# A decoder layer on one core: another plan for the small fillers, and weight splits two heads ahead

## The chip, the cores and the metric

The kernel runs on one core of a Trainium2 chip. Five engines work on their own instruction streams, each strictly in its written order, and meet only at semaphores: TensorE (PE, matmuls and transposes), VectorE (DVE), ScalarE (ACT), GpSimd (POOL) and SyncE (SP, which issues the large DMAs). The metric is the time of the execution on the device in microseconds.

## What is computed

One post-norm decoder layer in float32 on x of 4 x 256 x 256 (four batches, 256 tokens, 256 channels), cut to what matters:

```python
q, k, v = (x @ Wq), (x @ Wk), (x @ Wv)          # 16 heads of 128
q, k = rmsnorm(q, q_rms_w), rmsnorm(k, k_rms_w)
scores = einsum(q, k) / sqrt(128) - dist * slope[h]    # causal
y = rmsnorm(softmax(scores) @ v, subln_w)
x = layernorm(x + y @ Wproj)
query, key = ctx @ Wq2.T + bq, ctx @ Wk2.T + bk        # cross attention from ctx_1024
x = layernorm(x + x @ softmax(query @ key.T).T)
gate, up = sigmoid(bitlinear(x, w_gate)), bitlinear(x, w_up)
x = layernorm(x + bitlinear(gate * up, w_down))        # weights rounded to -1, 0, 1 times a scale
```

## The kernel before, in words

The loop of every engine runs over steps n = 0 to 79. A step is software-pipelined: head n of the 64 (4 batches x 16 heads) is projected to q, k and v, head n-1 has its q and k transposed and its scores made, head n-2 its probabilities transposed and multiplied by v, head n-3 its output transposed, head n-4 is projected to the output. "Live" stages fall away at both ends. Between them a step has two slots for a small piece of other work of PE, `filler(n, "a")` ahead of the projection of tile 1 and `filler(n, "b")` behind the product with v. `filler_plan` (L46) says which piece is in which slot. The names there: XW and CT transpose the cross-attention weights and the context, CQ and CK make queries and keys, EN the energies, AT transposes the attention, XT transposes x of a later batch, WS sums the weight magnitudes, FF transposes one of twelve pieces of feed-forward weights. The entries of `tail` are the second and third sub-layer of each batch. Who reads a filler's result does so in `consume` (L604 on ACT, L864 on DVE): XW, CT, CK, AT, XT, FF on ACT, and CQ, WS, the maximum of EN and the low part of XT on DVE. `exponentials` (ACT) and `norm_cross` (DVE) follow EN, and AT's transposes wait for `norm_cross`.

The heads of a step are normalised per tile of 128 tokens (t = 0 and 1) in a round trip: PE's projection `qkv(t, n)`, ACT's `squares`, DVE's `sums`, POOL's power `qk_pow(t, n)` (L376), DVE's `norm(t, n)`. `norm(0, n)` is the first that PE's next step needs, `norm(1, n)` stands at the beginning of DVE's step n+1, and PE transposes both at L533. ACT's copies qT and kT (L690, L691) follow these transposes.

The projection weights are split in a high and a low part of reduced float32, once for each of the 16 heads in the first batch: `w_hi` (L583, ACT) converts, `split_lo` (L354, POOL, three pieces) subtracts. Heads 0 and 1 are made ahead of the loop. From then on ACT's step n calls `w_hi(n + 2)` behind `squares(1, n)`, and POOL's step n calls `split_lo(n + 1, ...)`: piece 0 ahead of `qk_pow(0, n)`, pieces 1 and 2 behind it. `split_lo` waits for the semaphore `w_hi_split` at piece 0. SyncE loads a head's raw weights when the split of the head four before it is done, and stores the split heads for the later batches.

Of the kernel before, what the change touches and what calls it, by code (L numbers as in the profile page):

```python
# [38 lines left out]
BANK = 512  # L39


FF_PLACES = ((6, "a"), (7, "a"), (8, "b"), (9, "a"), (10, "a"), (11, "a"), (12, "a"), (13, "a"), (14, "a"), (15, "a"),
             (16, "a"), (17, "a"))


def filler_plan(batches, heads):  # L46
    plan = [(0, "a", "XW", 0), (0, "b", "CT", 0), (1, "a", "CT", 1), (1, "b", "CQ", 0), (2, "a", "CK", 0),
# [3 lines left out]
    plan += [(n, slot, "FF", i) for i, (n, slot) in enumerate(FF_PLACES)]  # L51
    tail = [(1, "a", "X", 0), (1, "b", "M", 0), (2, "a", "X", 1), (2, "b", "M", 1), (3, "b", "Q", 0),
# [3 lines left out]
    for b in range(batches):  # L56
        plan += [(heads * (b + 1) + 4 + s, slot, kind, 2 * b + t) for s, slot, kind, t in tail]
    spare = (7, 0, 1, 2, 3, 5)
    used = dict.fromkeys(spare, 0)
    table, late = {}, 0  # L60
    for k, (n, slot, kind, arg) in enumerate(sorted(plan)):
        bank = 7
        if n > heads * batches + 4:
            bank = spare[late % len(spare)]
            late += 1
        table[n, slot] = (kind, arg, k, bank, used[bank])
        used[bank] += 1
    return table


def decoder_kernel(nc, x, ctx_in, wq, wk, wv, wproj, q_rms, k_rms, subln, xwq, xbq, xwk, xbk,
# [3 lines left out]
    H = wq.shape[1] // D  # L75
# [12 lines left out]
    LEAD = 2  # L88
# [5 lines left out]
    PLAN = filler_plan(B, H)  # L94
# [3 lines left out]
    with ctx:  # L98
# [232 lines left out]
        def _(pool):  # L331
# [49 lines left out]
            for n in range(LAST):  # L381
                live = [k <= n < STEPS + k for k in range(5)]
                b, s = (n - 4) // H - 1, (n - 4) % H
                if live[3]:
                    pool.wait_ge(s_ssy, n - 2)
                    wait(pool, s_yn, n - 3)
                    pool.tensor_tensor(y_rstd[:], y_sum[:], minus_half[:], ALU.pow).then_inc(s_ry, 1)  # L387
                if LEAD <= n + 1 < H:
                    split_lo(n + 1, 0)
                if live[0]:  # L390
                    qk_pow(0, n)
                if LEAD <= n + 1 < H:
# [19 lines left out]
        def _(pe):  # L412
# [110 lines left out]
            for n in range(LAST):  # L523
# [25 lines left out]
                if live[2]:  # L549
# [3 lines left out]
                    pe.matmul(ps_y[:, 0, :], pT[:, 0:P], v[:, 0, :], start=True, stop=True)  # L553
                    pe.matmul(ps_y[:, 1, :], pT[:, P:2 * P], v[:, 0, :], start=True, stop=False)  # L554
                    pe.matmul(ps_y[:, 1, :], pT[:, 2 * P:3 * P], v[:, 1, :], start=False, stop=True).then_inc(s_y, 1)  # L555
                filler(n, "b")
                if live[3]:
                    pe.wait_ge(s_yn, n - 2)
                    pe.wait_ge(s_pT, min(n - 1, STEPS))
# [4 lines left out]
                if live[4]:  # L564
                    m = n - 4
                    b, h = m // H, m % H
                    pe.wait_ge(s_yT, m + 1)
                    if h == 0:
                        wait(pe, s_res, TT * b)
                    if b == 0 and h % 4 == 0:  # L570
                        pe.wait_ge(s_wp[h // 4], 16)
                    for t in range(TT):
                        last = pe.matmul(ps_o[:, t, :], yT[:, m % 3, t * P:(t + 1) * P], wp[:, h, :],  # L573
                                         start=(h == 0 and t == 0), stop=(h == H - 1), skip_group_check=True)
                    last.then_inc(s_pj, 1)


        @block.scalar
        def _(act):
# [9 lines left out]

            act.wait_ge(s_xT, 1)  # L590
            act.copy(xT_hi[:, :, 0:T], ps[:, 0, :].rearrange("p (k t) -> p k t", k=KC)).then_inc(s_xhi, 1)
            for h in range(LEAD):
                w_hi(h)

            def exponentials(b, bank):
                act.wait_ge(s_xmax, b + 1)
# [75 lines left out]
            for n in range(LAST):  # L672
# [17 lines left out]
                    act.activation(qT[:], ps_qT, ACT.Copy, scale=qk_scale)  # L690
                    act.activation(kT[:], ps_kT, ACT.Copy, scale=1.0 / SLOPE[(n - 1) % H]).then_inc(s_qkT, 1)  # L691
                consume(n, "a")
                if (n - 1, "b") in PLAN and PLAN[n - 1, "b"][0] == "EN":
                    exponentials(PLAN[n - 1, "b"][1], PLAN[n - 1, "b"][3])
                if live[0]:
                    squares(1, n)
                if n < H - LEAD:
                    w_hi(n + LEAD)
                if 2 <= n < 5:
                    sum_ff(n + 1)  # L700
                if b >= 0 and s == 7:
# [10 lines left out]
        def _(dve):  # L712
# [180 lines left out]
            for n in range(LAST):  # L893
# [2 lines left out]
                if b < 0:  # L896
                    s = -1
                A, A2 = 2 * b, 2 * b + 1
                ff = [m for m, _ in FF_PLACES]
                if live[1]:  # L900
                    norm(1, n - 1)
                if live[3]:
# [2 lines left out]
                    dve.tensor_reduce(y_sum[:], sqy[:], AX.X, ALU.add).then_inc(s_ssy, 1)  # L905

                consume(n - 1, "b")
                if n in ff:
                    quantise_ff(ff.index(n))
                if (n - 2, "b") in PLAN and PLAN[n - 2, "b"][0] == "EN":  # L910
                    norm_cross(PLAN[n - 2, "b"][1])
                if s == 0:
                    residual0(A)
                if s == 1:
# [40 lines left out]

                if 1 <= n < 4:
                    sum_ff(n - 1)
                if n + 1 in ff:
                    scale_ff(ff.index(n + 1))
                    unround_ff(ff.index(n + 1))  # L960
                if s == 0:
                    normed(0, A, x1[:, 0])
                if s == 2:
# [38 lines left out]
```

## Time and profile before

| | us |
|---|---|
| median of the runs | 435.63 |
| all runs | 435.37 to 435.67 |
| the profiled execution, time | 435.63 |
| the profiled execution, span | 433.8 |

The time of the profiled execution is 1.83 us longer than its span. The rows below are of that execution. In a timeline row the first number is the start in us from the start of the span, the second the length; equal neighbours on an engine are drawn together with their count. An instruction may start before its neighbour is done, so lengths overlap by a little and the distance of two starts is the better measure of what one costs its engine. Brackets tell how long the engine was idle just before and on whom it waited.

### The profile page before, as it was taken

The numbers are of one execution on the slowest core, as the hardware profiler recorded it, in microseconds if no ns is written. First come the engines' busy times: TensorE is split into PE (matmuls) and PEld (weight loads), VectorE is DVE, ScalarE is ACT, GpSimd is POOL, SyncE is SP. The second block draws the span as 40 slices with busy tenths as digits, with TensorE's granted clock in tenths as the row PEclk, the third lists the DMA queues.
The fourth block names the chain that finished last, engine by engine and source line by source line (L and its number), as shares of the span: only waits on it lengthen the run. The fifth ranks groups of instructions, "written<-read, shape, count | busy, mean of one in ns | idle before, by whom it ended". The sixth has DMA issues, their size and how long they took to land.

```text
span 433.8 us, 9089 instructions
## 1 busy us (share of the span) xinstructions
PE 400.5 (92%) x2602; PEld 367.1 (85%) x2612; DVE 320.2 (74%) x1002; ACT 268.3 (62%) x752; POOL 189.6 (44%) x298
## 2 busy tenths in 40 slices
PE   3999999999999999999999999999999999995562
PEld 3789999999989899999999898999999899983321
DVE  2688887877587778877687778976687888774573
ACT  3698787766556657666665567666665667752150
POOL 2667778864334433344354333443354324442101
PEclk9999999999999999999999999999999999999585
DMA  7999546364022443243024234332033442000000
GB/s 212 335 334 349 197 177 228 124 244 195 2 73 81 140 147 122 97 147 99 0 75 137 89 142 145 124 107 87 2 104 117 146 146 75 2 25 0 0 2 24
DMA packets 28737, 52.62 MB, mean 121 GB/s; under 512 B 2577, under 2 KB 22289, under 8 KB 28689
## 3 DMA queue, kind: packets, MB, share of 16 engines
q1 hardware_dynamic: 27968, 52.04, 35.2%
q8 instruction: 22, 0.36, 0.3%
q14 instruction: 27, 0.21, 0.1%
q10 hardware_dynamic: 720, 0.00, 0.1%
HBM read 41.55 MB, written 10.49 MB: 120 GB/s over the span
## 4 chain that ended last, share of the span: by engine, by line
PE 86%; DVE 7%; ACT 3%; issue 3%; DMA 1%; POOL 0%; SPq 0%; POOLq 0%; DVEq 0%; ACTq 0%
PE ps L519 30%; PE ps L573 12%; PE ps L533 6%; PE ps L548 6%; PE ps L539 5%; PE ps L562 3%; PE ps L553 3%; PE ps L547 3%; PE ps L555 3%; PE ps L554 3%; PE ps L492 3%; PE ps L480 2%; PE ps L501 2%; PE ps L497 1%; DMA w_raw<-in_L_attn_Wv 1%
## 5 line engine op out<-in xcount | busy, mean ns | idle before, releaser
L519 PE MATMUL ps<-w_hl,xT_hi 128*128 128x384 f32 x512 | 151.0, 376 | 2.8 <-DVE w_hl L738 2.8
L379 POOL TENSOR_TENSOR qk_rstd<-qk_sum,minus_half 128x2 f32<-128x2 f32 x128 | 92.8, 725 | 135.8 <-DVE qk_sum L757 135.3
L757 DVE TENSOR_REDUCE qk_sum<-sq 128x2 f32<-128x258 f32 x128 | 53.9, 421 | 67.4 <-ACT sq L660 66.9
L660 ACT ACTIVATE sq<-ps 128x256 f32<-128x256 f32 x128 | 49.4, 386 | 82.3 <-PE ps L519 81.5
L519 PEld LDWEIGHTS ps<-w_hl,xT_hi 128*128 128x128 f32 x512 | 91.8, 191 | 9.1 <-issue 4.2
L519 PE MATMUL ps<-w_hl,xT_lo 128*128 128x384 f32 x256 | 86.9, 340 | 0.0
L387 POOL TENSOR_TENSOR y_rstd<-y_sum,minus_half 128x2 f32<-128x2 f32 x64 | 48.2, 752 | 71.2 <-DVE y_sum L905 71.2
L573 PE MATMUL ps<-wp,yT 128*128 128x256 f32 x256 | 65.7, 380 | 0.0
L751 DVE TENSOR_TENSOR qk_n<-ps,qk_rstd 128x256 f32<-128x256 f32 x128 | 54.2, 423 | 11.5 <-POOL qk_rstd L379 9.1
L708 ACT ACTIVATE sqy<-ps 128x258 f32<-128x258 f32 x64 | 24.8, 388 | 39.3 <-PE ps L555 38.9
L519 PEld LDWEIGHTS ps<-w_hl,xT_lo 128*128 128x128 f32 x256 | 48.4, 189 | 0.0
L573 PEld LDWEIGHTS ps<-wp,yT 128*128 128x128 f32 x256 | 43.7, 190 | 3.4
L533 PE MATMUL ps<-ident,qk_n 128*128 128x128 f32 x256 | 38.6, 273 | 1.7 <-issue 1.1
L548 PE MATMUL ps<-kT,qT 128*128 128x256 f32 x128 | 38.2, 380 | 0.0
L533 PEld LDWEIGHTS ps<-ident,qk_n 128*128 128x128 f32 x256 | 31.1, 140 | 5.8 <-issue 3.9
L931 DVE COPY pT<-ps 128x384 f32<-128x384 f32 x64 | 35.1, 548 | 0.2
L664 ACT COPY v_sb<-ps 128x128 f32<-128x128 f32 x128 | 33.9, 265 | 0.0
L539 PE MATMUL ps<-ident,prob 128*128 128x128 f32 x192 | 31.6, 273 | 0.7 <-ACT yT L684 0.5
L679 ACT ACTIVATE prob<-score,neg_max 128x256 f32<-128x256 f32 x64 | 32.0, 500 | 0.0
L690 ACT ACTIVATE qT<-ps,vecs 128x256 f32<-128x256 f32 x64 | 30.7, 480 | 1.5 <-PE ps L533 1.5
L684 ACT ACTIVATE yT<-ps,vecs 128x256 f32<-128x256 f32 x64 | 30.2, 472 | 2.0 <-PE ps L562 1.9
L360 POOL TENSOR_TENSOR w_hl<-w_raw,w_hl 128x256 fp32r<-128x256 f32 x42 | 30.5, 740 | 0.0
(127 smaller groups left out, 752.4 us busy)
## 6 DMA issues: line engine op xcount, KB each, us to landing
w_hl<-w_store SPq DMA_DIRECT2D x36, 768.0 KB, 4.3
w_store<-w_hl SPq DMA_DIRECT2D x12, 768.0 KB, 3.9
w_raw<-in_L_attn_Wq SPq DMA_DIRECT2D x16, 128.0 KB, 3.3
w_raw<-in_L_attn_Wk SPq DMA_DIRECT2D x16, 128.0 KB, 3.5
w_raw<-in_L_attn_Wv SPq DMA_DIRECT2D x16, 128.0 KB, 4.0
wp<-in_L_attn_Wproj SPq DMA_DIRECT2D x4, 512.0 KB, 7.4
ff_raw<-in_L_ffn_w_gate SPq DMA_DIRECT2D x1, 1024.0 KB, 6.0
ff_raw<-in_L_ffn_w_up SPq DMA_DIRECT2D x1, 1024.0 KB, 9.1
```

The costliest lines, as they stand in the source:

```text
L379: pool.tensor_tensor(qk_rstd[:, t, :], qk_sum[:, t, :], minus_half[:], ALU.pow).then_inc(s_rs[t], 1)
L387: pool.tensor_tensor(y_rstd[:], y_sum[:], minus_half[:], ALU.pow).then_inc(s_ry, 1)
L519: last = pe.matmul(ps[:, t, 0:3 * D], xa[:, k, tok], w_hl[:, place(h), wa, k * 3 * D:(k + 1) * 3 * D], start=(i == 0), stop=(i == len(part ...
L533: last = pe.transpose(dst[:, t * P:(t + 1) * P], qk_n[:, t, a, :], ident[:])
L539: last = pe.transpose(ps_pT[:, i * P:(i + 1) * P], prob[:, i * P:(i + 1) * P], ident[:])
L548: pe.matmul(ps_s[:, S1], qT[:, P:T], kT[:], start=True, stop=True).then_inc(s_s, 1)
L573: last = pe.matmul(ps_o[:, t, :], yT[:, m % 3, t * P:(t + 1) * P], wp[:, h, :], start=(h == 0 and t == 0), stop=(h == H - 1), skip_group_c ...
L660: act.activation(sq[:, t, :, 0:D], ps[:, t, 0:2 * D].rearrange("p (a d) -> p a d", a=2), ACT.Square).then_inc(s_sq[t], 1)
L664: act.copy(v_sb[:, n % 3, t, 0:D], ps[:, t, 2 * D:3 * D]).then_inc(s_v[t], 1)
L751: dve.tensor_tensor(qk_n[:, t], ps[:, t, 0:2 * D].rearrange("p (a d) -> p a d", a=2), r, ALU.mult).then_inc(s_qkn[t], 1)
L757: dve.tensor_reduce(qk_sum[:, t, :], sq[:, t], AX.X, ALU.add).then_inc(s_ss[t], 1)
L931: dve.tensor_copy(pT[:], ps_pT).then_inc(s_pT, 1)
```

## The change

Three things are edited. The plan of fillers is another one: the cross-attention pieces of all batches and the transposes of x stand in slots "a" up to step 15, one kind behind the other, and the twelve FF pieces in slots "b" of steps 6 to 17. Slot "b" itself moves on PE from behind the product with v to behind the output projection. With it DVE's work for FF is laid out anew: `scale_ff` at the end of the step before, `unround_ff` early and `quantise_ff` late in the step. What follows EN moves up: `exponentials` runs in the same step as the energies, behind `squares(1, n)`, and `norm_cross` in the next. Last, the splits: ACT's `w_hi(n + 2)` stands ahead of `squares(1, n)`, and POOL subtracts head n+2 in step n, no longer head n+1.

```diff
 def filler_plan(batches, heads):
-    plan = [(0, "a", "XW", 0), (0, "b", "CT", 0), (1, "a", "CT", 1), (1, "b", "CQ", 0), (2, "a", "CK", 0),
-            (3, "b", "EN", 0), (5, "a", "WS", 0), (5, "b", "AT", 0), (7, "b", "EN", 1), (9, "b", "AT", 1),
-            (11, "b", "XT", 1), (16, "b", "CQ", 1), (17, "b", "CK", 1), (18, "b", "EN", 2), (19, "b", "XT", 2),
-            (20, "b", "AT", 2), (31, "b", "EN", 3), (33, "b", "AT", 3), (34, "b", "XT", 3)]
-    plan += [(n, slot, "FF", i) for i, (n, slot) in enumerate(FF_PLACES)]
+    plan = [(1, "a", "XW", 0), (1, "b", "CT", 0), (2, "a", "CT", 1), (2, "b", "CQ", 0), (3, "a", "CK", 0),
+            (4, "a", "EN", 0), (4, "b", "WS", 0), (5, "a", "AT", 0), (5, "b", "XT", 1), (6, "a", "EN", 1),
+            (7, "a", "AT", 1), (8, "a", "CQ", 1), (9, "a", "CK", 1), (10, "a", "EN", 2), (11, "a", "AT", 2),
+            (12, "a", "EN", 3), (13, "a", "AT", 3), (14, "a", "XT", 2), (15, "a", "XT", 3)]
+    plan += [(FF_STEP + i, "b", "FF", i) for i in range(12)]
...
-                if LEAD <= n + 1 < H:
-                    split_lo(n + 1, 0)
+                if n < H - LEAD:
+                    split_lo(n + LEAD, 0)
                 if live[0]:
                     qk_pow(0, n)
-                if LEAD <= n + 1 < H:
-                    split_lo(n + 1, 1)
-                    split_lo(n + 1, 2)
+                if n < H - LEAD:
+                    split_lo(n + LEAD, 1)
+                    split_lo(n + LEAD, 2)
...
-                filler(n, "b")
...
                     last.then_inc(s_pj, 1)
+                filler(n, "b")
...
                 consume(n, "a")
-                if (n - 1, "b") in PLAN and PLAN[n - 1, "b"][0] == "EN":
-                    exponentials(PLAN[n - 1, "b"][1], PLAN[n - 1, "b"][3])
+                if n < H - LEAD:
+                    w_hi(n + LEAD)
                 if live[0]:
                     squares(1, n)
-                if n < H - LEAD:
-                    w_hi(n + LEAD)
+                if (n, "a") in PLAN and PLAN[n, "a"][0] == "EN":
+                    exponentials(PLAN[n, "a"][1], PLAN[n, "a"][3])
...
                 consume(n - 1, "b")
-                if n in ff:
-                    quantise_ff(ff.index(n))
-                if (n - 2, "b") in PLAN and PLAN[n - 2, "b"][0] == "EN":
-                    norm_cross(PLAN[n - 2, "b"][1])
+                if 0 <= ff < 12:
+                    unround_ff(ff)
+                if (n - 1, "a") in PLAN and PLAN[n - 1, "a"][0] == "EN":
+                    norm_cross(PLAN[n - 1, "a"][1])
...
                 consume(n, "a")
+                if 0 <= ff < 12:
+                    quantise_ff(ff)
...
-                if n + 1 in ff:
-                    scale_ff(ff.index(n + 1))
-                    unround_ff(ff.index(n + 1))
+                if 0 <= ff + 1 < 12:
+                    scale_ff(ff + 1)
```

The rows below print an engine's instructions in their order, with the semaphores that they wait for; behind the change all lines of the code stand one to three lines earlier or later.

POOL, the first instructions of the loop, before (L379 is the power, L360 the subtraction of a piece):

```order
L379 TENSOR_TENSOR qk_rstd<-qk_sum,minus_half 128x2 [waits sums_tile0_done]
L379 TENSOR_TENSOR qk_rstd<-qk_sum,minus_half 128x2 [waits sums_tile1_done]
L360 TENSOR_TENSOR w_hl<-w_raw,w_hl 128x256 [waits w_hi_split]
L379 TENSOR_TENSOR qk_rstd<-qk_sum,minus_half 128x2 [waits qk_tile0_normed,sums_tile0_done]
L360 TENSOR_TENSOR w_hl<-w_raw,w_hl 128x256 x2
```

and with the change:

```order
L359 TENSOR_TENSOR w_hl<-w_raw,w_hl 128x256 [waits w_hi_split]
L378 TENSOR_TENSOR qk_rstd<-qk_sum,minus_half 128x2 [waits sums_tile0_done]
L359 TENSOR_TENSOR w_hl<-w_raw,w_hl 128x256 x2
L378 TENSOR_TENSOR qk_rstd<-qk_sum,minus_half 128x2 [waits sums_tile1_done]
L359 TENSOR_TENSOR w_hl<-w_raw,w_hl 128x256 [waits w_hi_split]
```

The first head to be subtracted, head 2, has moved from step 1 to step 0, ahead of both powers.

ACT, the middle of step 7, from the squares of tile 0 to the conversion, before:

```order
L660 ACTIVATE sq<-ps 128x2x128 [waits sums_tile0_done,qkv_tile0_done]
L664 COPY v_sb<-ps 128x128 [waits y_done]
L690 ACTIVATE qT<-ps,vecs 128x256 [waits scores_done,qk_turned]
L691 ACTIVATE kT<-ps 128x256
L631 COPY wgT<-ps 128x2x2x128 [waits filler_filled]
L660 ACTIVATE sq<-ps 128x2x128 [waits sums_tile1_done,qkv_tile1_done]
L664 COPY v_sb<-ps 128x128
L588 CAST w_hl<-w_raw 128x768 [waits qkv_tile1_done,w_ring1_stored,w_raw1_loaded]
```

and with the change:

```order
L659 ACTIVATE sq<-ps 128x2x128 [waits sums_tile0_done,qkv_tile0_done]
L663 COPY v_sb<-ps 128x128 [waits y_done]
L689 ACTIVATE qT<-ps,vecs 128x256 [waits scores_done,qk_turned]
L690 ACTIVATE kT<-ps 128x256
L621 COPY attn<-ps 128x512 [waits filler_filled]
L587 CAST w_hl<-w_raw 128x768 [waits qkv_tile1_done,w_ring1_stored,w_raw1_loaded]
L659 ACTIVATE sq<-ps 128x2x128 [waits sums_tile1_done,qkv_tile1_done]
L663 COPY v_sb<-ps 128x128
```

The conversion (CAST) has passed the squares of tile 1 and stands behind the copy of an AT filler.

DVE, the beginning of step 7 with the change (L750 is norm, L904 y_sum, L779 unround_ff, the next two are norm_cross):

```order
L750 TENSOR_TENSOR qk_n<-ps,qk_rstd 128x256 [waits qk_turned,v_tile1_copied,rstd_tile1_done]
L904 TENSOR_REDUCE y_sum<-sqy 128x2 [waits y_rstd_done,y_squared]
L779 TENSOR_SCALAR ff_round<-ff_round 128x512 [waits ff_rounded]
L762 RECIPROCAL attn_sum<-attn_sum 128x2 [waits filler_bank7_read]
L763 TENSOR_TENSOR attn_raw<-attn_raw,attn_sum 128x512 [waits dve_own_order]
```

Before, `norm_cross` of batch 1 stood in step 9 like this, and AT took the slot behind the product with v in that step; now AT stands ahead of the projection of tile 1 in step 7.

## Rows read from the trace of the kernel before

**Rows 1.** Page: PE's busy time and slices, and POOL's subtractions (count, busy, mean ns).

```profile
PE 400.5 (92%) x2602; PEld 367.1 (85%) x2612; DVE 320.2 (74%) x1002; ACT 268.3 (62%) x752; POOL 189.6 (44%) x298
...
PE   3999999999999999999999999999999999995562
...
L360 POOL TENSOR_TENSOR w_hl<-w_raw,w_hl 128x256 fp32r<-128x256 f32 x42 | 30.5, 740 | 0.0
```

**Rows 2.** Timeline of PE: L533 opens steps 1, 14, 21, 31, 35 and 36.

```profile
8.75 0.52 PE L519 MATMUL ps<-w_hl,xT_lo 128*128 128x384 f32 x1
...
14.41 0.63 PE L533 MATMUL ps<-ident,qk_n 128*128 128x128 f32 x4 [0.61 <-DVE qk_n L751]
...
60.51 0.39 PE L471 MATMUL ps<-ident,ff_q 128*128 128x128 bf16 x4
...
88.39 0.60 PE L533 MATMUL ps<-ident,qk_n 128*128 128x128 f32 x4
...
130.78 0.60 PE L533 MATMUL ps<-ident,qk_n 128*128 128x128 f32 x4
...
193.38 0.60 PE L533 MATMUL ps<-ident,qk_n 128*128 128x128 f32 x4
...
216.24 0.60 PE L533 MATMUL ps<-ident,qk_n 128*128 128x128 f32 x4
...
221.50 0.60 PE L533 MATMUL ps<-ident,qk_n 128*128 128x128 f32 x4
```

**Rows 3.** Timeline of POOL, its block in step 4.

```profile
31.61 0.74 POOL L360 TENSOR_TENSOR w_hl<-w_raw,w_hl 128x256 fp32r<-128x256 f32 x1
32.31 0.69 POOL L379 TENSOR_TENSOR qk_rstd<-qk_sum,minus_half 128x2 f32<-128x2 f32 x1
32.96 1.42 POOL L360 TENSOR_TENSOR w_hl<-w_raw,w_hl 128x256 fp32r<-128x256 f32 x2
34.34 0.69 POOL L379 TENSOR_TENSOR qk_rstd<-qk_sum,minus_half 128x2 f32<-128x2 f32 x1
```

**Rows 4.** Timelines of ACT and DVE: the conversion, qT and kT, and two norms.

```profile
22.88 0.85 ACT L588 CAST w_hl<-w_raw 128x768 fp32r<-128x768 f32 x1
...
26.07 0.47 ACT L690 ACTIVATE qT<-ps,vecs 128x256 f32<-128x256 f32 x1
26.44 0.38 ACT L691 ACTIVATE kT<-ps 128x256 f32<-128x256 f32 x1
...
24.89 0.41 DVE L751 TENSOR_TENSOR qk_n<-ps,qk_rstd 128x256 f32<-128x256 f32 x1
...
35.06 0.42 DVE L751 TENSOR_TENSOR qk_n<-ps,qk_rstd 128x256 f32<-128x256 f32 x1 [0.71 <-POOL qk_rstd L379]
```

**Rows 5.** Timelines of ACT and DVE: what consumes fillers, and the feed-forward weights.

```profile
21.41 0.69 ACT L619 ACTIVATE cross<-ps,vecs 128x512 f32<-128x512 f32 x1 [0.44 <-PE ps L446]
...
17.91 1.21 DVE L731 TENSOR_REDUCE w_sum<-ff_raw 128x1 f32<-128x1024 f32 x1
...
30.80 0.68 DVE L882 TENSOR_REDUCE neg_xmax<-ps 128x2 f32<-128x512 f32 x1
...
38.50 0.15 DVE L874 TENSOR_REDUCE w_total<-ps 128x3 f32<-128x6 f32 x1
...
39.53 0.39 DVE L757 TENSOR_REDUCE qk_sum<-sq 128x2 f32<-128x258 f32 x1
...
59.26 0.42 DVE L786 TENSOR_SCALAR ff_q<-ff_round 128x512 bf16<-128x512 f32 x1
59.59 0.16 DVE L763 RECIPROCAL attn_sum<-attn_sum 128x2 f32<-128x2 f32 x1
59.79 0.69 DVE L764 TENSOR_TENSOR attn_raw<-attn_raw,attn_sum 128x512 f32<-128x512 f32 x1
```

**Rows 6.** Windows: length, busy time of PE, PEld, DVE, ACT, POOL, then PE's clock.

```profile
126.00:128.00 2.00, 1.40 (x11) 1.00 (x10) 1.82 (x5) 0.54 (x2) 1.16 (x3) 1.00 0.36 66
...
390.00:395.00 5.00, 3.82 (x25) 2.87 (x23) 2.20 (x8) 2.18 (x6) 0.69 (x1) 1.00 0.00 0
```

More of the change, by code:

```diff
@@ L39 @@
 BANK = 512
-FF_PLACES = ((6, "a"), (7, "a"), (8, "b"), (9, "a"), (10, "a"), (11, "a"), (12, "a"), (13, "a"), (14, "a"), (15, "a"),
-             (16, "a"), (17, "a"))
+FF_STEP = 6
 def filler_plan(batches, heads):
-    plan = [(0, "a", "XW", 0), (0, "b", "CT", 0), (1, "a", "CT", 1), (1, "b", "CQ", 0), (2, "a", "CK", 0),
[3 rows of a table removed]
-    plan += [(n, slot, "FF", i) for i, (n, slot) in enumerate(FF_PLACES)]
+    plan = [(1, "a", "XW", 0), (1, "b", "CT", 0), (2, "a", "CT", 1), (2, "b", "CQ", 0), (3, "a", "CK", 0),
[3 rows of a table added]
+    plan += [(FF_STEP + i, "b", "FF", i) for i in range(12)]
     tail = [(1, "a", "X", 0), (1, "b", "M", 0), (2, "a", "X", 1), (2, "b", "M", 1), (3, "b", "Q", 0),
@@ L591, in _ @@
             act.copy(xT_hi[:, :, 0:T], ps[:, 0, :].rearrange("p (k t) -> p k t", k=KC)).then_inc(s_xhi, 1)
-            for h in range(LEAD):
-                w_hi(h)
+            w_hi(0)
+            w_hi(1)
             def exponentials(b, bank):
@@ L898, in _ @@
                 A, A2 = 2 * b, 2 * b + 1
-                ff = [m for m, _ in FF_PLACES]
+                ff = n - FF_STEP
                 if live[1]:
```

## The prediction

> **What bounds the kernel now.** I read the page first: TensorE (PE) is busy 92% of the span, and its slices stand at 9 from the second one to the tail [rows 1]. The large waits in the list of waits belong to the other engines, which are early. So the length of a step is PE's own work. The timeline of PE gives it: a step without filler lasts 221.50 - 216.24 = 5.26 us [rows 2], and the thirteen steps 1 to 13 last 88.39 - 14.41 = 73.98 us, from the first transpose of step 1 to that of step 14 [rows 2], 5.69 each. Any loop of waits through the other engines that is longer than this becomes the new bound. I then looked for such loops where the change moves instructions: the splitting of the projection weights, which runs in steps 0 to 13.
>
> **The loop that the change closes.** Before, ScalarE (ACT) converts the high part of head n+2 at the end of step n, and GpSimd (POOL) subtracts the low part of it a step later: POOL never waits for a conversion. In the changed kernel POOL subtracts head n+2 in the same step n, ahead of its power for tile 0 (qk_pow(0, n)). It cannot start before ACT's conversion of step n. That stands on ACT behind the copies of qT and kT, and those wait for PE's transposes of qk_n, which wait for norm(1, n-1), which waits for POOL's last power of step n-1. So POOL's block of a step starts only when a round trip over DVE, PE and ACT has ended:
>
> - norm starts 0.03 after the power (35.03 to 35.06, [rows 3, 4]) and takes 0.42: 0.45 us.
> - From its end (24.89 + 0.41 = 25.30) to the start of the qT copy at 26.07, over four transposes on PE: 0.77 [rows 4].
> - qT starts to kT starts 0.37, kT itself takes 0.38, of which some 0.12 overlaps the next instruction: 0.63 [rows 4].
> - The conversion takes 0.85 [rows 4], and 0.05 passes to POOL.
> - POOL's block is subtraction, power, two subtractions, power: 34.34 + 0.69 - 31.61 = 3.42 us [rows 3]. Nothing of it is new, it only starts later and all in one piece.
>
> Sum: 0.45 + 0.77 + 0.63 + 0.85 + 0.05 + 3.42 = 6.17. The 42 subtractions average 0.74 [rows 1] where this block has 0.71, so 6.3 us is my value; its bounds are 6.1 and 6.5. It is longer than PE's 5.26 plus any one small filler, so PE, which never waited, now waits in each of these steps, mostly ahead of the transposes of qk_n.
>
> **What lengthens single steps of that loop.** The new plan puts the cross-attention fillers into slot "a", and what consumes them stands inside the loop: ACT's copies are ahead of its conversion, DVE's work between norm(0, n) and sums(1, n) is ahead of POOL's last power.
>
> - ACT copies: XW (step 1) +0.3; CT (step 2) +0.6; CK (steps 3 and 9) +1.1 each, as ACT waits 0.44 for the matmul and then needs 0.69 [rows 5].
> - Energies (EN, steps 6, 10, 12): the maximum takes 0.68 and quantise_ff 0.42 [rows 5]; sums(1, n) is then late for POOL, about +0.6. Step 4 has no quantising: +0.1. CQ (step 8): the same place, +0.65.
> - AT (steps 7, 11, 13). Its transposes wait for norm_cross, which now runs in the very step that transposes, behind norm, y_sum and unround_ff. From the start of norm: 0.33 + 0.33 + 0.34, reciprocal and product 0.20 + 0.69 [rows 5], 0.11 to PE, 0.66 to ACT, copy 0.47, makes 3.13, where the conversion stands at 0.42 + 0.77 + 0.63 = 1.82 otherwise: +1.3 each. In step 5 the weight scales (39.53 - 38.50 = 1.03 us, [rows 5]) come into that row of DVE work, but unround_ff doesn't: +2.0.
> - Steps 1 to 3: DVE's sum of absolute weights takes 1.21 [rows 5] and stands ahead of norm(1): about +0.3 each (bounds 0 and 1.2).
>
> That is 0.6 + 0.9 + 1.4 + 0.1 + 2.0 + 0.6 + 1.3 + 0.65 + 1.1 + 0.6 + 1.3 + 0.6 + 1.3 = 12.45 us for steps 1 to 13. With 13 x 6.3 = 81.9 they last 94.35, against 73.98: **+20.4**. Ahead of them, in step 0, POOL's power now waits for a conversion (0.85) and a subtraction (0.7) that were not ahead of it, less 0.3 in which it idled anyway: **+1.3**.
>
> **What comes back.** PE's work is the same in total, so fillers that leave later steps shorten them by all they cost. Steps 14 to 20 lasted 130.78 - 88.39 = 42.39 [rows 2]. Afterwards they are 7 x 5.27 = 36.9, plus four FF fillers and two XT. Four FF transposes are busy 0.39 [rows 2], with their neighbours overlapped some 0.23 of step; an XT with four float32 transposes some 0.5. Together 38.85: **-3.5**. A part of this is no PE work at all: in 126 to 128 us PE was busy 1.40 of 2.00 [rows 6], since DVE did norm_cross, x_lo and the first residual in one step; two of the three leave it. Another 0.35 of late start in step 21 goes with it. Steps 31 to 34 last 216.24 - 193.38 = 22.86 [rows 2], with EN, AT and XT of batch 3; without them 4 x 5.27 = 21.08: **-1.8**.
>
> Edits with one answer: filler "b" behind the projection and the earlier splits and stores on SyncE give slack where nothing waits. Weight loads come earlier or at the same time relative to their use. The tail behind step 64 isn't touched.
>
> Sum: 20.4 + 1.3 - 3.5 - 0.35 - 1.8 = +16.0. The profiled execution has a span of 433.8 and a time of 435.63, which is also the median of the runs. 433.8 + 16.0 = 449.8; with the 1.83 around the span 451.6.
>
> **The clock.** With this loop PE is busy about 5.7 of 7.3 us, 78%. In 390 to 395 us it was busy 3.82 of 5.00, 76%, at a granted clock of 1.00 (2.4 GHz) [rows 6]. So I leave the clock at its upper level. The Trainium skill, "TensorE: Matmul & The Clock Gate", section "A second HAM failure mode: psum-queue depth-cycling", tells of a kernel in which short idle pieces between groups of matmuls made the clock go back and forth. By that rule the first 14 steps could run at 1.2 GHz; the rows speak against it. A little of it is in my range: before 11 us a matmul of 384 columns takes 0.52 [rows 2], longer than later, and if PE's new idle time in step 0 keeps it at that pace for a step or two, 2 to 4 us are added.
>
> **The rivals.**
> - *The loop closes, but its side terms are hidden.* If the fillers' consumers fall into time in which the loop waits anyway, it is 13 x 6.3 - 73.98 + 1.3 - 5.7 = +3.5, 439.1 us. For it: three of them are on DVE, which has free time. Against: each was followed in program order to the instruction that waits. Chance 0.09.
> - *Faster: the conversion is never late.* If ACT reached the conversion before POOL wanted it, PE would stay the bound, the fillers would only change place, and the stall near 127 us with the late start behind it (about 1.2) would go: 434.4. The point from which it decides is a loop below 5.3 us plus the fillers of the step. Against it: POOL's block alone is 3.42, and 1.85 for the way there is less than norm and the two copies with their handovers take. Chance 0.05.
> - *The clock falls in the first 14 steps.* PE's 5.7 of work would be 11.4 at 1.2 GHz, 4.1 over the loop, times 13: about +53, near 505. Chance 0.04.
>
> **How the numbers follow.** Forecast 451.6, chance 0.82. The base of the loop is uncertain by 0.15 to 0.2 in 13 steps (2 to 3 us), the side terms by about 4 in all, step 0 and a slow start by up to 4 upward. That gives 443 to 459 for the forecast. The first rival lies just below, at 439 to 443; leaving it and the other two out leaves no more than 2 in 10, so this is also the range. A difference of 0.2% (0.9 us) is about what a measurement can tell from no change. Faster by more: 0.05; within: 0.02; slower: 0.93.
>
> **What would show it.** In the profile after, the transposes of qk_n must wait for DVE's qk_n in steps 1 to 14, POOL's w_hl subtractions must be released by ACT's conversion, and steps 4 to 13 must last 6.3 to 8.3 us, with AT steps about 1.3 over plain ones and none at 5.5. The first transpose of step 14 should come near 110 us instead of 88.39. Steps 16 to 19 should be 5.5 and 5.3, and the rest of the kernel as before. If POOL's subtraction waits for nothing, the loop doesn't exist and the prediction falls; if the steps stand at 6.3 throughout, the first rival holds; if matmuls of 384 columns take 0.5 behind 15 us, the clock has done it.

## The result and the profile after

| | before | after |
|---|---|---|
| median of the runs (without the profiled execution), us | 435.56 | 455.63 |
| all runs, us | 435.37 to 435.67 | 453.67 to 457.16 |
| the profiled execution, time / span, us | 435.63 / 433.8 | 455.92 / 454.1 |

The ratio is 1.0459, with a 95% interval of 1.0417 to 1.0501: 4.6% slower. Forecast were 451.6 us, in a range of 443 to 459.

The page after: busy times, slices, and POOL's subtractions and the power, where [rows 1] had no idle time ahead of the subtractions.

```profile
PE 408.9 (90%) x2602; PEld 366.2 (81%) x2612; DVE 320.5 (71%) x1002; ACT 268.7 (59%) x752; POOL 190.1 (42%) x298
...
PE   3787999888999999999999999999999999997462
...
L359 POOL TENSOR_TENSOR w_hl<-w_raw,w_hl 128x256 fp32r<-128x256 f32 x42 | 30.7, 746 | 38.5 <-ACT w_hl L587 38.5
```

The instructions are the same 9089, and DVE, ACT and POOL are busy for as long as before. PE's slices fall to 7 and 8 in the first quarter. POOL idles 38.5 us ahead of its subtractions, and all of it ends with ACT's conversion at L587. It had been 0.0. (9.3 of it are in step 0, where POOL has nothing else to do. Idle time of POOL is no loss by itself; whether it costs is what the experiments ask.) The list of waits up to 125 us has this wait first, and DVE's norm behind it:

```profile
POOL w_hl L359 <- ACT w_hl L587: 38.5, 14, 9.3
DVE qk_n L750 <- POOL qk_rstd L378: 35.1, 17, 3.3
```

The timeline of PE gives the lengths of steps; L532 opens steps 1, 14, 21, 31 and 35, as L533 did in [rows 2]:

```profile
16.74 1.07 PE L532 MATMUL ps<-ident,qk_n 128*128 128x128 f32 x4
...
115.01 0.63 PE L532 MATMUL ps<-ident,qk_n 128*128 128x128 f32 x4 [0.23 <-issue]
...
154.36 0.60 PE L532 MATMUL ps<-ident,qk_n 128*128 128x128 f32 x4
...
216.60 0.60 PE L532 MATMUL ps<-ident,qk_n 128*128 128x128 f32 x4
...
237.70 0.60 PE L532 MATMUL ps<-ident,qk_n 128*128 128x128 f32 x4
```

| stretch | before | forecast | after | difference |
|---|---|---|---|---|
| to the first transpose of step 1 | 14.41 | 15.7 | 16.74 | +2.33 |
| steps 1 to 13 | 73.98 | 94.35 | 98.27 | +24.29 |
| steps 14 to 20 | 42.39 | 38.85 | 39.35 | -3.04 |
| step 21 | 6.72 | 6.37 | 6.37 | -0.35 |
| steps 31 to 34 | 22.86 | 21.08 | 21.10 | -1.76 |

Steps 22 to 30 are together equal within 0.01 us. That sums to +21.5. The span grew by 20.3: the stretch behind the last step's transposes, 454.1 - 408.75 = 45.35, is 1.1 shorter than the 433.8 - 387.31 = 46.49 of before. Its instructions are the same in both. The last section shows that its length differs between executions, so the 1.1 us is not an effect of the change.

One turn of the loop, step 7 (a step with AT and FF), read across the engines from the timelines of DVE, PE, ACT and POOL. It answers to [rows 3], [rows 4] and [rows 5]:

```profile
60.76 0.42 DVE L750 TENSOR_TENSOR qk_n<-ps,qk_rstd 128x256 f32<-128x256 f32 x1
...
61.10 0.41 DVE L904 TENSOR_REDUCE y_sum<-sqy 128x2 f32<-128x258 f32 x1
...
61.43 0.42 DVE L779 TENSOR_SCALAR ff_round<-ff_round 128x512 f32<-128x512 f32 x1
...
61.76 0.16 DVE L762 RECIPROCAL attn_sum<-attn_sum 128x2 f32<-128x2 f32 x1
...
61.95 0.69 DVE L763 TENSOR_TENSOR attn_raw<-attn_raw,attn_sum 128x512 f32<-128x512 f32 x1
...
62.79 0.63 PE L462 MATMUL ps<-ident,attn_raw 128*128 128x128 f32 x4 [0.16 <-DVE attn_raw L763]
...
63.46 0.59 ACT L621 COPY attn<-ps 128x512 f32<-128x512 f32 x1 [0.41 <-PE ps L462]
63.94 0.84 ACT L587 CAST w_hl<-w_raw 128x768 fp32r<-128x768 f32 x1
...
64.86 0.73 POOL L359 TENSOR_TENSOR w_hl<-w_raw,w_hl 128x256 fp32r<-128x256 f32 x1 [2.46 <-ACT w_hl L587]
...
65.54 0.69 POOL L378 TENSOR_TENSOR qk_rstd<-qk_sum,minus_half 128x2 f32<-128x2 f32 x1
...
66.19 1.60 POOL L359 TENSOR_TENSOR w_hl<-w_raw,w_hl 128x256 fp32r<-128x256 f32 x2
...
67.75 0.77 POOL L378 TENSOR_TENSOR qk_rstd<-qk_sum,minus_half 128x2 f32<-128x2 f32 x1
...
68.55 0.42 DVE L750 TENSOR_TENSOR qk_n<-ps,qk_rstd 128x256 f32<-128x256 f32 x1
```

From norm to norm it is 68.55 - 60.76 = 7.79 us. Each line is released by the one above it, or follows it on its own engine. The bracket at 64.86 is POOL's wait for the conversion, the one at 63.46 shows that ACT idled 0.41 for AT, so here the path goes over norm_cross and not over qT and kT. POOL's block is 67.75 + 0.77 - 64.86 = 3.66, where the forecast had 3.42.

### The profile page after: what moved, and what is told of

The parts are those of the page before. It is cut to its first block, busy times and chain, and to the rows that moved or that the text cites. A ratio compares the mean times of both kernels' runs of the same rounds, so it can differ in the third digit from the quotient of the medians.

```text
span 454.1 us, 9089 instructions
## 1 busy us (share of the span) xinstructions
PE 408.9 (90%) x2602; PEld 366.2 (81%) x2612; DVE 320.5 (71%) x1002; ACT 268.7 (59%) x752; POOL 190.1 (42%) x298
## 4 chain that ended last, share of the span: by engine, by line
PE 68%; issue 11%; POOL 10%; DVE 6%; ACT 2%; SPq 1%; DMA 1%; POOLq 0%; DVEq 0%; ACTq 0%
PE ps L518 23%; PE ps L571 10%; PE ps L532 5%; PE ps L547 5%; PE ps L538 4%; POOL qk_rstd L378 4%; POOL w_hl L359 4%; PE ps L491 3%; PE ps L552 3%; PE ps L554 3%; PE ps L553 3%; PE ps L546 3%; PE ps L560 2%; POOL y_rstd L386 2%; PE ps L500 2%
## 5 line engine op out<-in xcount | busy, mean ns | idle before, releaser
L750 DVE TENSOR_TENSOR qk_n<-ps,qk_rstd 128x256 f32<-128x256 f32 x128 | 54.2, 424 | 42.7 <-POOL qk_rstd L378 40.1
L359 POOL TENSOR_TENSOR w_hl<-w_raw,w_hl 128x256 fp32r<-128x256 f32 x42 | 30.7, 746 | 38.5 <-ACT w_hl L587 38.5
L532 PE MATMUL ps<-ident,qk_n 128*128 128x128 f32 x256 | 39.3, 276 | 5.0 <-issue 4.9
L532 PEld LDWEIGHTS ps<-ident,qk_n 128*128 128x128 f32 x256 | 30.4, 141 | 11.9 <-issue 10.1
L547 PE MATMUL ps<-kT,qT 128*128 128x256 f32 x128 | 38.5, 382 | 0.0
L677 ACT ACTIVATE prob<-score,neg_max 128x128 f32<-128x128 f32 x64 | 25.5, 398 | 20.9 <-DVE neg_max L954 20.9
```

What stands on the lines that cost most here:

```text
L359: pool.tensor_tensor(w_hl[:, place(h), 1, cols], raw, w_hl[:, place(h), 0, cols].bitcast(F32), ALU.subtract).then_inc(s_lo, 1)
L532: last = pe.transpose(dst[:, t * P:(t + 1) * P], qk_n[:, t, a, :], ident[:])
L547: pe.matmul(ps_s[:, S1], qT[:, P:T], kT[:], start=True, stop=True).then_inc(s_s, 1)
L750: dve.tensor_tensor(qk_n[:, t], ps[:, t, 0:2 * D].rearrange("p (a d) -> p a d", a=2), r, ALU.mult).then_inc(s_qkn[t], 1)
```

## The experiments

The lengths of single steps, in us, from the timelines of PE, for all kernels but e7 and e8, which have parts of their own below:

| step (slot a) | before | after | e1 | e2 | e3 | e4 | e5 | e6 | e9 | e10 |
|---|---|---|---|---|---|---|---|---|---|---|
| 4 (EN, b: WS) | 5.38 | 8.23 | 6.99 | 7.09 | 8.23 | 7.21 | 7.31 | 6.91 | 8.63 | 8.23 |
| 5 (AT) | 6.18 | 7.02 | 6.13 | 7.22 | 6.40 | 6.19 | 8.57 | 6.28 | 7.01 | 7.92 |
| 6 (EN) | 5.54 | 7.12 | 6.42 | 6.97 | 7.13 | 6.47 | 6.31 | 6.63 | 7.13 | 7.13 |
| 7 (AT) | 6.44 | 7.80 | 6.00 | 6.92 | 6.80 | 6.77 | 7.48 | 6.28 | 7.79 | 7.45 |
| 8 (CQ) | 5.50 | 7.47 | 6.40 | 7.35 | 7.47 | 6.47 | 7.14 | 6.43 | 7.96 | 7.47 |
| 9 (CK) | 6.00 | 7.96 | 6.40 | 6.92 | 6.82 | 6.84 | 7.95 | 6.80 | 8.44 | 7.95 |
| 10 (EN) | 5.54 | 7.46 | 6.42 | 6.92 | 7.46 | 6.47 | 7.49 | 6.44 | 7.97 | 7.47 |
| 11 (AT) | 6.00 | 7.79 | 5.99 | 6.91 | 6.80 | 6.77 | 7.78 | 6.58 | 7.93 | 7.45 |

(The fillers in brackets are those of the changed kernel; before and e2 have FF in most of these slots.)

### e1: POOL one head behind again

```diff
-                if n < H - LEAD:
-                    split_lo(n + LEAD, 0)
+                if LEAD <= n + 1 < H:
+                    split_lo(n + 1, 0)
```

(and likewise for pieces 1 and 2)

> The changed kernel with POOL's subtractions put back one step (head n+1 in step n, as before); the new filler plan and ACT's early conversion stay. Theory (the loop conversion, subtraction, power, norm, transposes, copies bounds steps 1 to 13): the loop is open, PE is the bound again, first transpose of step 14 near 93 us (88.4 plus 4.3 of PE work moved in), the whole 434 to 438 us. Rival (the new filler plan and its waits make the steps long): 448 to 456 us, steps 1 to 13 still above 6.5 us.

Measured: 435.26 us, ratio to before 0.9996 (0.9979 to 1.0013). Steps 1 and 14 in the timeline of PE of e1:

```profile
14.65 0.63 PE L532 MATMUL ps<-ident,qk_n 128*128 128x128 f32 x4 [0.79 <-DVE qk_n L750]
...
95.05 0.60 PE L532 MATMUL ps<-ident,qk_n 128*128 128x128 f32 x4
```

The whole 20 us are gone with this one edit, so the wait of POOL for the same step's conversion is necessary to the loss. Step 14 begins 2 us later than I expected: 80.4 us for steps 1 to 13 against 78.3 of PE's work. Three idle times of PE make it up: 1.21 and 0.66 us ahead of the transposes of steps 2 and 4, and 0.34 ahead of WS in step 4.

### e2: the loop alone, in the kernel before

```diff
+                if n < H - LEAD:
+                    w_hi(n + LEAD)
                 if live[0]:
                     squares(1, n)
-                if n < H - LEAD:
-                    w_hi(n + LEAD)
```

and POOL's three subtractions for head n + LEAD, as in the change.

> The kernel before with only the two edits of the split: ACT converts head n+2 ahead of squares(1, n), POOL subtracts it in the same step. Theory: steps 1 to 13 last about 6.3 us plus what ACT copies in slot a (about 0.47 for each FF piece, 0.9 for the exponentials that stand ahead), 89 us together against 74, and step 0 2.3 more: 450 to 455 us. Rival (filler plan is the cause): 435 to 437 us.

Measured: 454.41 us, ratio 1.0440 (1.0399 to 1.0480). Steps 1 and 14 in its timeline of PE:

```profile
16.88 0.98 PE L533 MATMUL ps<-ident,qk_n 128*128 128x128 f32 x4
...
110.27 0.63 PE L533 MATMUL ps<-ident,qk_n 128*128 128x128 f32 x4 [0.93 <-issue]
```

The two edits of the split are also sufficient: with the old plan of fillers they cost 18.8 us (454.41 against the 435.62 of before beside them). A step with nothing but FF lasts 6.92 here, which is the loop's 6.3 and ACT's FF copy of 0.47 with 0.15 left over. Steps 1 to 13 last 93.39 us, 4 more than I had summed. A part of this is the clock: in step 2, which lasts 9.01 us, it fell (the columns are length, busy time of PE, PEld, DVE, ACT, POOL, then the clock, as in [rows 6]):

```profile
26.00:28.00 2.00, 2.00 (x5) 1.13 (x4) 0.31 (x1) 0.55 (x1) 0.00 (x0) 0.53 1.17 314
```

The step with the same filler (CK) in the changed kernel, step 3, has 7.86, so some 1.2 us of the profiled execution's loss is estimated to be the clock's.

### e3 and e4: the conversion ahead of the filler's copy, and ahead of qT

```diff
-                consume(n, "a")
                 if n < H - LEAD:
                     w_hi(n + LEAD)
+                consume(n, "a")
```

> The changed kernel with ACT's conversion ahead of the copy of slot a's filler, behind qT and kT. Theory: ACT's copies and the AT chain (norm_cross, transposes, copy) leave the loop, DVE's maxima stay in it; steps with XW, CT, CK and AT shorten by 0.3 to 1.3 us, together 7 to 9: 446 to 449 us. Rival (AT's and FF's waits on PE itself set these steps): 453 to 457 us.

Measured: 448.96 us, ratio 1.0309 (1.0268 to 1.0350). AT steps fall by 1.0 and CK by 1.14, EN and CQ steps stay (7.13, 7.47, 7.46), as they must if DVE's maxima hold those. Together steps 1 to 13 lose 6.97 us, the lower end of what was expected.

In e4 the same three lines stand directly behind `squares(0, n)`.

> The changed kernel with ACT's conversion directly behind squares(0, n), ahead of qT and kT; POOL is as in the changed kernel. Theory: the loop no longer passes over norm(1), PE's transposes and the two copies; what is left (power 0, norm 0, projection, squares 0, conversion, subtraction) is about 4.5 us, under PE's own work: 435 to 441 us. Rival (it is POOL's same-step subtraction as such, wherever the conversion stands): 452 to 457 us.

Measured: 440.58 us, ratio 1.0121 (1.0102 to 1.0140). POOL still subtracts in the same step. In steps 6 to 13 it now waits 0.7 to 1.1 us for the conversion, and most of the loss is gone, so what costs is not the same step as such but the way over norm(1), PE's transposes and qT and kT. In e4 the timelines of POOL, DVE and PE at the end of step 9 read:

```profile
69.62 0.69 POOL L378 TENSOR_TENSOR qk_rstd<-qk_sum,minus_half 128x2 f32<-128x2 f32 x1
...
72.63 0.42 DVE L750 TENSOR_TENSOR qk_n<-ps,qk_rstd 128x256 f32<-128x256 f32 x1
...
73.84 0.60 PE L532 MATMUL ps<-ident,qk_n 128*128 128x128 f32 x4
```

norm(1) is done at 73.05 and PE takes its result 0.8 us later: it is no longer what PE waits for.

### e5: the weight scales and FF later

```diff
-            (4, "a", "EN", 0), (4, "b", "WS", 0), (5, "a", "AT", 0), (5, "b", "XT", 1), (6, "a", "EN", 1),
+            (4, "a", "EN", 0), (4, "b", "XT", 1), (5, "a", "AT", 0), (5, "b", "WS", 0), (6, "a", "EN", 1),
...
-FF_STEP = 6
+FF_STEP = 8
```

> The changed kernel with WS in slot b of step 5 and XT of batch 1 in slot b of step 4 (swapped), and the twelve FF pieces from step 8 on, not from step 6. Read by steps. Theory, term by term: step 4 no longer holds PE for ACT's last sum of weights and falls from 8.2 to about 6.6 us; step 6 (energies without quantise_ff) falls from 7.1 to about 6.6, step 7 (AT without unround_ff ahead of norm_cross and without FF's quantising) from 7.8 to about 7.3; steps 18 and 19 grow by 0.23 each. Whole: 453 to 454.5 us against 455.6. Rival (steps 4 to 7 are set by the split loop alone, 6.3 us plus copies): steps 6 and 7 stay within 0.1 us.

Measured: 454.93 us, ratio 1.0480 (1.0442 to 1.0518). Step 6 falls by 0.8, step 7 by 0.3, steps 18 and 19 grow by 0.27: as expected, the rival's 0.1 is excluded. The whole is just above what was expected, and steps 4 and 5 are a miss. Together they are 15.88 against 15.25. Timelines of ACT and DVE of e5:

```profile
44.63 1.06 ACT L653 ACTIVATE attn<-ff_raw 128x1024 f32<-128x1024 f32 x1
...
46.09 0.42 DVE L904 TENSOR_REDUCE y_sum<-sqy 128x2 f32<-128x258 f32 x1 [0.85 <-ACT sqy L707]
...
47.25 0.69 DVE L723 TENSOR_TENSOR xT_lo<-ps,xT_hi 128x512 fp32r<-128x512 f32 x1 [0.74 <-ACT xT_hi L624]
...
47.86 0.15 DVE L762 RECIPROCAL attn_sum<-attn_sum 128x2 f32<-128x2 f32 x1
```

In step 4 ACT's exponentials and its last sum of weights stand ahead of the squares of y, and DVE's y_sum waits for these. That alone is not new: in the changed kernel y_sum waits 0.84 us and starts at 45.95. New is XT's low part (xT_lo), which now stands between y_sum and norm_cross (L762), waits 0.74 us for XT's conversion on ACT and takes 0.69. norm_cross starts at 47.86, where the changed kernel has 46.87, while PE is 0.8 us earlier and so waits for it ahead of AT. So what step 4 gave back was lost in step 5. No run moves WS without XT.

### e6: POOL's power for tile 0 first

```diff
-                if n < H - LEAD:
-                    split_lo(n + LEAD, 0)
                 if live[0]:
                     qk_pow(0, n)
+                if n < H - LEAD:
+                    split_lo(n + LEAD, 0)
```

> The changed kernel with POOL's power for tile 0 ahead of piece 0 of the subtraction; all else as changed. Theory: only power 1 is still behind the three subtractions, the loop loses one power and the handover (6.2 to 5.6 us), norm(0, n) is early again, and DVE's maxima no longer delay power 1. Plain and EN steps come near PE's own work (6.3 to 6.5), AT steps near 7.1, step 0 loses 1.5: 442 to 447 us. Rival (the order of POOL inside the step does not matter, only that it waits for the same step's conversion): 453 to 456 us.

Measured: 440.81 us, ratio 1.0154 (1.0124 to 1.0184), better than I expected. From step 6 on EN steps are at 6.4 to 6.6, and AT steps at 6.3 to 6.6, not at 7.1. Order inside POOL's step decides some two thirds of the loss. Steps 1 and 14 in its timeline of PE:

```profile
15.54 0.63 PE L532 MATMUL ps<-ident,qk_n 128*128 128x128 f32 x4 [1.91 <-DVE qk_n L750]
...
99.78 0.41 PE L532 MATMUL ps<-ident,qk_n 128*128 128x128 f32 x2
```

### e7: all of the split as before

e1, and ACT's conversion behind `squares(1, n)` again.

> The changed kernel with all of the split as before: conversion behind squares(1, n), POOL one head behind. What is left is the new filler plan. Theory: 1.2 us of stall near step 20 are gained and small new waits (AT for norm_cross, FF for the exponentials) take some of it back: 433.5 to 436 us, no difference to before that is clear. Rival (the new plan alone costs): above 438.

Measured: 436.05 us, ratio 1.0038 (1.0016 to 1.0061). That is 0.4% slower than before, with the interval above 1, where I expected no clear difference: with the loop open, the new plan of fillers does not gain, it costs a little. The profiled execution shows it ahead of the last stretch: the last transposes start at 388.67, against 387.31 before (and 388.46 in e1). Its step 4 lasts 8.05 us (ACT's last sum of weights again, PE waits 1.0 us for it), where e1 has 6.99, while steps 20 and 21 are 1.6 us shorter (AT's 0.44 included) as in all kernels with the new plan.

### e8: only the batch 2 fillers, in the kernel before

```diff
-            (11, "b", "XT", 1), (16, "b", "CQ", 1), (17, "b", "CK", 1), (18, "b", "EN", 2), (19, "b", "XT", 2),
-            (20, "b", "AT", 2), (31, "b", "EN", 3), (33, "b", "AT", 3), (34, "b", "XT", 3)]
+            (11, "b", "XT", 1), (12, "b", "CQ", 1), (13, "b", "CK", 1), (14, "b", "EN", 2), (16, "b", "AT", 2),
+            (18, "b", "XT", 2), (31, "b", "EN", 3), (33, "b", "AT", 3), (34, "b", "XT", 3)]
```

and FF's place (15, "a") becomes (15, "b").

> The kernel before with only CQ, CK, EN, AT and XT of batches 1 and 2 moved from steps 16 to 20 to slots b of steps 12 to 18 (and FF piece 9 from slot a to b of step 15). Theory: PE's work stays, the stall of steps 20 and 21 (DVE with norm_cross, x_lo and residual together) goes: step 20 from 6.56 to 5.3, step 21 from 6.72 to 6.37, and the whole 1.2 us shorter, 434.4. Rival: the stall belongs to the first residual alone and stays: 435.6.

Measured: 432.87 us, ratio 0.9970 (0.9949 to 0.9991): 0.3% faster than before, a small difference, but with the interval below 1. Step 20 is 5.28 and step 21 6.38. The windows of e8 over step 20 answer to [rows 6]:

```profile
124.00:126.00 2.00, 2.00 (x16) 1.97 (x15) 1.57 (x6) 1.19 (x4) 0.79 (x2) 1.00 0.01 4
126.00:128.00 2.00, 2.00 (x16) 1.95 (x15) 1.92 (x7) 0.73 (x3) 1.02 (x3) 1.00 0.14 22
```

PE is busy all of it, where it was 1.40 of 2.00. From step 1 to step 22 e8 takes 1.2 us less than the kernel before (121.86 against 123.09). Another 1.45 of the profiled execution is the stretch behind the last transposes (431.0 - 385.96 = 45.04 against 46.49). This is not e8's doing: seven other kernels, e1 among them, have 44.9 to 45.1 there, and e9 has 46.56 (last section).

### e9: ACT's FF copy twice

```diff
                     i, q = arg // 4, arg % 4
+                    if 1 <= arg < 7:
+                        act.copy(second[arg - 1], turned)
```

> The changed kernel in which ACT copies FF pieces 1 to 6 twice (once more to tiles that lie unused then), so in steps 8 to 13, at 0.46 us each. Theory of the excess of about 0.4 us over the sum in steps 8, 9, 10, 12 (ACT's row scores, probabilities, FF copy, yT, squares, qT is late for the loop): steps 8, 9, 10 and 12 grow by 0.4 to 0.46 us each, steps 11 and 13 (AT waits for norm_cross, ACT idles 0.4 there) by 0 to 0.1, together 1.6 to 2.0 us, near 457.5. Rival (ACT's row has slack, the excess is in POOL's or DVE's own lengths): no step grows by more than 0.1.

Measured: 458.55 us, ratio 1.0525 (1.0486 to 1.0564). Steps 8, 9, 10 and 12 grow by 0.49, 0.48, 0.51 and 0.48 us, steps 11 and 13 by 0.14: the whole of the added copy in the first four, nearly none in the others. So ACT's row is on the path in those steps. The sum is 2.24, a little above what was expected. The profiled execution is 4.0 us longer than that of the changed kernel; the rest is 0.40 in step 4 (the clock, last section), 0.13 ahead of step 1 and 1.21 in the stretch behind the last transposes.

### e10: norm_cross first

```diff
                 if live[1]:
                     norm(1, n - 1)
+                if (n - 1, "a") in PLAN and PLAN[n - 1, "a"][0] == "EN":
+                    norm_cross(PLAN[n - 1, "a"][1])
```

(and taken away behind `unround_ff`)

> The changed kernel with norm_cross on DVE directly behind norm(1, n-1), ahead of y_sum, the filler of slot b and unround_ff. Theory of the AT steps (AT's chain over norm_cross is part of the loop): the chain loses 0.67 us until ACT's kT copy, which ends 0.4 before the AT copy starts, bounds it: steps 7, 11 and 13 fall from 7.8 to about 7.4 us; step 5, which has the weight scales in that row too, falls by 0.3 to 1.4: together 1.5 to 2.6 us, 453 to 454 us. Rival (AT steps are set elsewhere): within 0.1 us in each step.

Measured: 455.02 us, ratio 1.0459 (1.0442 to 1.0475). Steps 7, 11 and 13 fall by 0.35, 0.34 and 0.34, near the 0.4 expected. Step 5 was expected to fall and grew by 0.90. There the clock fell (last section), so the expectation for it stays untested, and the whole is above the 453 to 454 us expected.

## Why the prediction was right, and where it was not

- **The loop, and that it is the bound.** Right, and shown both ways: e1 opens it and the loss is gone, e2 closes it in the old kernel and the loss is there. The base of 6.3 was a little short: POOL's block came out at 3.66 in step 7, since the two subtractions took 1.60 and the power 0.77 where [rows 3] have 1.42 and 0.69. One thing was wrong: PE was to wait mostly ahead of the transposes of qk_n. It does so ahead of steps 2 to 4 (1.0 us each; 0.61 had stood ahead of step 1 before, so "never waited" was too strong) and of step 6 (0.7). From step 7 on it idles 0.25 us or not at all there, and in most steps longer ahead of FF in slot b, which waits for the moved quantise_ff:

```profile
67.34 0.38 PE L470 MATMUL ps<-ident,ff_q 128*128 128x128 bf16 x4 [0.45 <-DVE ff_q L785]
```

- **DVE's maxima and AT in the loop.** Right. EN without FF's quantising is 6.31 in e5, against 7.12 with FF. The step that I gave 6.9 has 7.12 in step 6. AT steps have 7.8 for 7.6, and e10 moves them by what its chain allows. The term quantise_ff was mis-sized at 0.42. It takes 0.59 to 0.69 in steps 6 to 13, each time while POOL subtracts, and 0.41 or 0.42 in steps 14 to 17, where POOL has nothing left to subtract. Steps 10 and 14 in the timeline of DVE:

```profile
82.03 0.60 DVE L785 TENSOR_SCALAR ff_q<-ff_round 128x512 bf16<-128x512 f32 x1
...
118.17 0.41 DVE L785 TENSOR_SCALAR ff_q<-ff_round 128x512 bf16<-128x512 f32 x1
```

- **Steps 8, 9, 10 and 12.** Mis-sized: 0.5 us each above the forecast, 2.2 of the 3.9 us that steps 1 to 13 missed. I had followed only the way norm(1), transposes, qT. A second row of waits on ACT is longer in these steps: DVE's scores come late behind its maxima or its sums, then ACT does probabilities, the FF copy, yT and the squares before it gets to qT. In step 10, timelines of DVE and ACT:

```profile
83.09 0.41 DVE L954 CUSTOM_DVE_ANT_0 score<-ps,dist 128x256 f32<-128x256 f32 x1
...
83.55 0.41 ACT L677 ACTIVATE prob<-score,neg_max 128x128 f32<-128x128 f32 x1 [2.00 <-DVE neg_max L954]
...
83.98 0.42 DVE L750 TENSOR_TENSOR qk_n<-ps,qk_rstd 128x256 f32<-128x256 f32 x1
...
84.26 0.56 ACT L630 COPY wgT<-ps 128x512 bf16<-128x512 bf16 x1
...
85.09 0.38 ACT L659 ACTIVATE sq<-ps 128x256 f32<-128x256 f32 x1
...
85.50 0.50 ACT L689 ACTIVATE qT<-ps,vecs 128x256 f32<-128x256 f32 x1
```

  The bracket at 83.55 shows ACT waiting 2.00 us for the scores. From then on it has no gap up to qT, which starts 1.10 us behind the end of norm and not 0.77. e9 shows that this row carries what is added to it. What makes the scores late includes the longer quantise_ff; how much of the 0.5 us is its part, no run separates.
- **Steps 4 and 5.** Together 15.25 for 14.7, by luck: step 4 came out 1.8 above its forecast (8.23 for 6.4) and step 5 1.3 below (7.02 for 8.3). The weight scales were placed wrongly: I charged DVE's four small operations to step 5, and PE waited 1.61 us in step 4 for ACT's last sum of weights, which the moved exponentials precede. Moving WS together with XT (e5) gains nothing.
- **Step 0.** 2.33 for 1.3. The conversion of head 2 was now wanted before its weights were there: in the timeline of ACT after it has waited 0.97 us for the DMA. Earlier on its engine meant a new wait, for a transfer.

```profile
11.77 0.83 ACT L587 CAST w_hl<-w_raw 128x768 fp32r<-128x768 f32 x1 [0.97 <-DMA w_raw<-in_L_attn_Wv]
```

- **What comes back.** -5.15 for -5.65. Steps 16 to 21 and 31 to 34 are as forecast within 0.1, step 14 has 6.41 for 6.02: the loop's last lateness is worked off there, as e1, e4 and e6, at 6.00, show.
- **Slot b behind the projection.** I said that nothing waits there. It does: steps 23, 39 and 55 are 0.49 shorter each, the ones behind them 0.27 longer, and steps 29, 45 and 61 0.2 longer. In all it is nothing, but the step as put was wrong. All kernels with the new plan show this, and those with the old plan do not; slot b is the edit that reaches these steps, but no run has it alone.
- **The clock.** The chance of 0.04 was for a fall through all of the first steps, and that did not come. Smaller pieces did. The first is the slow start, which was in the range: matmuls of 384 columns still take 0.52 in step 1 after, up to 20 us, and 0.34 before from 11.8 us on. The profile after prints a clock of 1.00 there, so it is the lengths that tell: in e10 such a matmul at 18.12 us takes the same 0.52, and there the profile has the clock at 0.50. Short falls later on were seen in e2, e9 and e10, not in the profiled execution of the changed kernel (last section).
- **The rivals.** Side terms hidden (439.1): excluded, AT and CK steps move with them in e3. Conversion never late (434.4): excluded, POOL waits for it in all 14 steps, and e1, without this wait, takes 435.26.
- **The sum.** +16.0 was forecast. The stretches up to the last transposes give +21.5: 3.9 were missed in steps 1 to 13, 1.0 in step 0, 0.5 in what comes back, all in the same direction. That the whole came out only 4 us above the forecast is in part luck, as the stretch behind was 1.1 us shorter in this execution.

## What to carry to other kernels

When a producer and its consumer on two engines are a step apart, this distance is what keeps the engines' rows from closing to a loop; before it is taken away, follow the whole way round, with everything that stands ahead on each queue, and compare its length with the bounding engine's own step. A wait costs by its place on the queue: the same subtraction one line lower (e6) gives back some two thirds of the loss, the same conversion a few lines higher (e4) three quarters. For an engine that is always busy a plan of fillers can only win back its stalls; here that was one stall of 1.2 us, and moving a few pieces (e8) was enough.

## What the runs showed of the hardware

**The clock in short pieces.** The granted clock of TensorE fell for a short piece in e2 (shown with it), e9 and e10, with no idle time of PE above 1.61 us in the 9 us ahead of the fall. In e10 PE was busy 0.76 us of 44 to 46 us, since it waited 1.61 us for ACT's last sum of weights ahead of WS; then the windows of e10 read:

```profile
44.00:46.00 2.00, 0.76 (x5) 0.79 (x6) 1.75 (x6) 2.00 (x7) 0.20 (x2) 1.00 0.70 202
46.00:48.00 2.00, 2.00 (x13) 1.97 (x12) 1.11 (x5) 1.56 (x6) 0.59 (x1) 0.71 0.94 388
48.00:50.00 2.00, 2.00 (x9) 2.00 (x9) 0.56 (x1) 1.25 (x3) 0.00 (x0) 0.50 0.00 0
```

At 0.50 (1.2 GHz) the four transposes of AT took 1.06 us and two matmuls of 384 columns 0.99, against 0.61 and 0.59 in the changed kernel at 1.00. That is e10's step 5, which lasted 7.92 us where the changed kernel, with the same wait of 1.61 us, had 7.02. In e9 it was step 4:

```profile
38.00:40.00 2.00, 1.00 (x6) 0.97 (x6) 1.61 (x4) 1.12 (x4) 0.82 (x2) 0.79 0.47 137
40.00:42.00 2.00, 2.00 (x9) 1.73 (x7) 0.98 (x2) 1.47 (x3) 0.39 (x2) 0.50 1.05 406
```

with 8.63 for 8.23, although e9 adds nothing to that step. But in the profiled execution of the changed kernel the clock stayed at 1.00 over the same steps, with the same idle time of 1.61 us and the same busy time around it:

```profile
44.56:46.56 2.00, 0.77 (x5) 0.80 (x6) 0.99 (x4) 2.00 (x7) 0.20 (x2) 1.00 0.65 189
```

So this idle time and this busy share do not by themselves make the clock fall; what decides is not shown. The Trainium skill, "TensorE: Matmul & The Clock Gate", section "A second HAM failure mode: psum-queue depth-cycling", tells of a kernel in which short idle pieces between groups of matmuls made the clock go back and forth. The traces of e2, e9 and e10 agree with it by one such fall each, which made step 4 of e9 0.4 us longer and step 5 of e10 0.9; that of the changed kernel does not. I had set it aside by one window that was 76% busy at full clock [rows 6].

**The clock at the end.** Behind the last transposes all kernels have the same instructions, and the clock is at 0.50 in parts of that stretch, but not in the same parts. It lasts 44.9 to 45.1 us in eight of the profiled executions, 45.35 in that of the changed kernel, 46.49 in that of before, 46.25 in e6 and 46.56 in e9. The windows from 30 to 40 us behind the last transposes, first of before, then of e8:

```profile
417.31:422.31 5.00, 1.82 (x14) 1.36 (x15) 4.07 (x11) 3.14 (x4) 0.00 (x0) 0.87 0.00 0
422.31:427.31 5.00, 1.80 (x13) 1.06 (x11) 2.08 (x5) 1.52 (x2) 1.08 (x2) 0.50 0.08 26
...
415.96:420.96 5.00, 1.64 (x16) 1.17 (x16) 4.14 (x12) 3.14 (x4) 0.00 (x0) 1.00 0.00 0
420.96:425.96 5.00, 2.22 (x16) 1.48 (x16) 1.78 (x5) 1.28 (x2) 1.08 (x2) 0.82 0.08 26
```

Whole executions go with the mean clock as well. Of 23 executions of the kernel before, measured beside e5 to e8, six at 0.970 took 435.8 to 435.9 us, nine at 0.976 or 0.977 took 434.5 to 435.1, and six at 0.984 or 0.985 took 432.4 to 433.4. So the kernel before spreads over 3.5 us too, not only over the 0.3 of the table above, as the changed kernel does (453.67 at 0.981, 457.16 at 0.968). At equal mean clock e7 is 0.8 to 1.6 us longer than before and e8 0.9 to 1.9 shorter, so these two small differences are not the clock's alone. Where in an execution without a profile the clock was low is not on record.

**VectorE beside GpSimd.** The same operation of DVE, 128x512 from float32 to bfloat16, took 0.41 to 0.42 us alone and 0.59 to 0.69 while POOL subtracted. A change that moves two engines' work to the same time can lengthen an instruction, and the rows of before don't show it.
